# Four single output-projection tiles of a hybrid transformer layer stand at the ends of odd steps instead of even ones

## The chip, the cores and the metric

The kernel runs on one core of a Trainium2 chip. The metric is the device time of one execution in microseconds (us), and the time of a kernel is the median over its runs. The profile is one further execution, recorded by the hardware profiler. Engines are named as in the profile: PE is TensorE, DVE is VectorE, ACT is ScalarE, POOL is GpSimd, SP is SyncE.

## The reference

The input is 4 sequences of 512 positions and 512 channels. Four residual layers follow one another: attention A, a feed-forward block, attention B, and the feed-forward block again.

```python
x = x + attn_a(layernorm(x))   # 32 heads of 16, clip, q/k layer norm, ALiBi, causal
x = x + ffn(layernorm(x))      # 4-bit weights, silu(gate) * up, width 1376
x = x + attn_b(layernorm(x))   # 32 heads of 16, biases, causal
x = x + ffn(layernorm(x))

# an attention, per sequence and head
scores = q @ k.T * scale (+ slope * (key position - query position))
probs  = softmax(where(causal, scores, -inf))
out    = concat_heads(probs @ v) @ Wout.T      # (512, 512) @ (512, 512)
```

## The kernel before

Both attentions are built by the same function `attention`, called with `is_b` false and then true. It works through the B = 4 sequences ("batches" b = 0 to 3) as one software pipeline. The 32 heads form 16 pairs and 8 quads. Each batch has 18 steps (s = 0 to 17), and after the last batch there are 3 more steps. In step s (up to 15) the scores of head pair s are computed for their row maxima (the S tiles, line L627, read by DVE at L921 in steps 4 to 11 and at L925 in the others). In the same step the transposed scores of pair s-3 are computed (the T tiles, L637), whose exponentials ACT takes (L791). A step has three parts, 0, 1 and 2, and each part computes one S and one T tile for each of two heads. Ahead of the products PE puts causal masks into the banks (L611; L603 for the S tiles of pairs that DVE does not mask).

The rest of a batch's work hangs in the steps at fixed places, all written out by hand. In odd steps PE turns the q rows of the next quad at the start of part 0 and its k rows in part 1 (L576), and begins a product of probabilities and values (L654) in part 2. In even steps from 6 on it finishes that product in part 0 (L654), turns q with its maxima in part 1 (L576) and turns the product in part 2 (L664). DVE then divides that by the row sums in `normalise_out`: a reciprocal, L931, and a multiply into `attn`, L937. DVE does so between its maxima of part 1 and of part 2. DVE also takes layer-norm statistics at the end of steps 6 to 9 (L150), aggregates them at the end of step 9, and normalises at the end of step 11 (L162). In steps 12 to 15 the normalised rows are turned (L189), and ACT and DVE split them into a high and a low half (L184, L178). In steps 16 and 17 the next batch is projected.

The output projection of batch b-1 is done inside the steps of batch b. In steps 3 and 4 its four row tiles are turned (L671) and copied by ACT into `o_t` (L804). Then four times one row tile is multiplied by the output weights (`output`, L681: 4 products of 128x128 by 128x512, in fp32). DVE adds the result to the residual `x` (`add_out`, L946) as the last thing of its step. The last batch has no steps behind it, so its four outputs stand in the tail. In all, 24 of the 32 output tiles (3 batches, 4 tiles, 2 attentions) stand inside steps.

Every engine takes its instructions in the order in which they are written. Two resources of PSUM tie the engines together. Six banks form one ring, the slots: projections, S tiles, T tiles and output tiles take the next slot in turn, and PE waits before the write until the user six places back has been read (`take`). One more bank, `TURN_BANK`, holds all turned tiles one after another. PE waits until the last one has been read (`take_turn`): by an ACT copy for q, k and attn, by `normalise_out` for the values.

The change alters the function `sent(b, s)`, which says which output tile stands at the end of which step. Three places ask it: the list of slot users, PE's step, and DVE's step. In PE's step it is asked behind the products of part 2, so the next instructions of PE are the masks of the next step's part 0. After an even step these are followed by `turn_q`, and after an odd step by the product with the values (tiles 1 to 3).

Of the kernel before, what the change touches and what calls it, by code (L numbers as in the profile page):

```python
# [33 lines left out]
def program(nc, a, out):  # L34
    ctx = ExitStack()
    with ctx:
# [191 lines left out]
        def attention(is_b, w_out, biases, slopes, bias_out, broadcasts, tables):  # L228
# [132 lines left out]
                return (b - 1, QUADS - 2 + s // 2) if b >= 1 and s in (0, 2) else None  # L361

            def sent(b, s):
                return (b - 1, s // 2 - 2) if b >= 1 and s in (4, 6, 8, 10) else None

            def masked_by_vector(p):
                return 4 <= p < 12
# [4 lines left out]
            def slot_uses():  # L372
                uses = [("project", 0, u) for u in range(12)]
                for b, s in ALL_STEPS:
                    p, turned = scored(b, s), turning(b, s)
                    for part in range(3):
                        if s >= PAIRS and b + 1 < B and part < 2:
                            uses += [("project", b + 1, 4 * (s - PAIRS) + 2 * part + half) for half in range(2)]
                        for h in range(2):
                            if p is not None:  # L380
                                uses.append(("S", b, head_unit(p, part, h)))
                            if turned is not None:
                                uses.append(("T", turned[0], head_unit(turned[1], part, h)))
                    if s == STEPS - 1 and b + 1 < B:
                        uses += [("project", b + 1, u) for u in range(8, 12)]
                    if sent(b, s) is not None:
                        uses.append(("out",) + sent(b, s))
                return uses + [("out", B - 1, i) for i in range(NT)]
# [42 lines left out]
            with nc.Block() as block:  # L431
# [69 lines left out]
                def _(pe):  # L501
# [183 lines left out]
                    def step(b, s):  # L685
# [35 lines left out]
                        if sent(b, s) is not None:  # L721
                            output(b - 1, (sent(b, s)[1],))
# [925 lines left out]
```

How the kernel before makes its waits and increments, by code:

```python
        def hold(engine, semaphore, value):  # L93
            engine.wait_ge(semaphore, value)
            engine.sem_inc(waits_over, 1)
# [12 lines left out]
        def weight_scale(dve, n, undo, stat, allmax, scale):  # L109
            dve.tensor_reduce(rmax, chunk_max[:, 0:n], AX.X, ALU.max).then_inc(stat, 1)
            dve.wait_ge(allmax, 1)
            dve.tensor_scalar(gmax, gmax, 1e-30, None, ALU.max).then_inc(stat, 1)
            dve.wait_ge(stat, 2)
            dve.reciprocal(scale, gmax).then_inc(stat, 1)
            dve.tensor_scalar(undo, gmax, 1.0 / (W_TOP * X_SCALE), None, ALU.mult).then_inc(stat, 1)
            dve.wait_ge(stat, 4)
            dve.tensor_scalar(scale, scale, W_TOP, None, ALU.mult).then_inc(stat, 1)
            dve.wait_ge(stat, 5)
# [32 lines left out]
            def aggregate(self, dve, q):  # L152
                hold(dve, self.stats, q * NT + NT)
                for i in range(NT):
                    dve.bn_aggr(self.mv[:, i, :], self.raw[:, i, :]).then_inc(self.aggr, 1)
                dve.wait_ge(self.aggr, q * NT + NT)
                dve.tensor_scalar(self.var, self.mv[:, :, 1], EPS, None, ALU.add).then_inc(self.eps, 1)
# [1 line left out]
            def scale(self, dve, q, i):  # L159
                if i == 0:
                    dve.wait_ge(self.inv, q + 1)
                dve.tensor_scalar(self.xn[:, i, :], self.rows(q, i), self.mv[:, i, 0:1],
                                  self.rstd[:, i:i + 1], ALU.subtract, ALU.mult).then_inc(self.xn_ready, 1)
```

## Time and profile before

| | us |
|---|---|
| median of 3 runs | 2009.8 |
| the runs | 2009.27 to 2014.1 |
| profiled execution, its own time | 2013.4 |
| span of its trace | 2011.6 |
| PE busy | 1868.5 (93%) |
| DVE busy | 932.1 (46%) |
| ACT busy | 814.0 (40%) |
| POOL busy | 145.6 (7%) |

The share is busy time over the span. PE's matmuls are pipelined, so neighbouring instructions overlap in the records, and the distance from start to start is the better measure of what one costs. Idle time is given in brackets in a timeline row, with the instruction that ended it.

### The profile page before, as it was taken

What the parts mean: (1) busy time and instruction counts of PE and PEld (TensorE: products, weight loads), DVE (VectorE), ACT (ScalarE), POOL (GpSimd) and SP (SyncE); (2) the same over time, 40 slices, a digit from 0 to 9 for tenths busy, and PEclk for the clock granted to TensorE, in tenths of its full rate; (3) what the DMA queues carried; (4) which work ended last, traced back from release to release, by engine and by line L of the source; (5) the groups of instructions that cost most, each with busy time, mean ns of one, the idle gap of its engine ahead of it and who ended that gap; (6) DMA issues with size and microseconds to landing.
All of it is one profiled execution on the core that took longest, in us unless ns stands there. A gap on an engine that the chain in (4) does not pass through costs nothing. (4 is left out here: it accounts for less than half of the span.)

```text
span 2011.6 us, 31249 instructions
## 1 busy us (share of the span) xinstructions
PE 1868.5 (93%) x12737; PEld 984.1 (49%) x12737; DVE 932.1 (46%) x2459; ACT 814.0 (40%) x1472; POOL 145.6 (7%) x157
## 2 busy tenths in 40 slices
PE   6999999999999999999988999998999999999998
PEld 2444444444444446556544444444444444565564
DVE  6864464455355244344317605624542562443332
ACT  3554454455445432222325534544453554322221
POOL 2000000000000031011030100100000000210000
PEclk8999999999999999999999999999999999999999
DMA  5000000000000242000010000000000013300000
GB/s 187 18 1 1 1 1 2 1 1 1 1 1 27 44 131 75 1 1 0 1 32 1 1 1 1 1 1 1 1 1 1 1 33 75 107 22 1 22 21 22
DMA packets 47102, 42.37 MB, mean 21 GB/s; under 512 B 14512, under 2 KB 35504, under 8 KB 46704
## 3 DMA queue, kind: packets, MB, share of 16 engines
q1 hardware_dynamic: 46960, 40.36, 6.9%
q8 instruction: 103, 1.69, 0.3%
q14 instruction: 39, 0.32, 0.1%
HBM read 35.31 MB, written 5.05 MB: 20 GB/s over the span
## 5 line engine op out<-in xcount | busy, mean ns | idle before, releaser
L791 ACT ACTIVATE probs<-banks 128x512 f32<-128x512 f32 (+1 forms) x768 | 362.1, 523 | 246.3 <-PE banks L637 246.2
L627 PE MATMUL banks<-k_t,scaled_out 31*128 31x512 f32 (+3 forms) x2048 | 384.1, 470 | 0.0
L637 PE MATMUL banks<-q,k_t 32*128 32x512 f32 (+3 forms) x2048 | 384.1, 470 | 0.0
L925 DVE TENSOR_REDUCE qp<-banks 128x1 f32<-128x512 f32 (+3 forms) x512 | 220.3, 483 | 300.7 <-PE banks L627 300.6
L921 DVE CUSTOM_DVE_ANT_0 banks<-banks,tri 128x512 f32<-128x512 f32 (+3 forms) x512 | 239.0, 518 | 128.0 <-PE banks L627 128.0
L1319 PE MATMUL banks<-x_hi,gu 128*128 128x512 f16 (+1 forms) x704 | 268.5, 381 | 0.0
L1319 PE MATMUL banks<-x_lo,gu 128*128 128x512 f16 (+1 forms) x704 | 266.8, 379 | 0.0
L611 PE MATMUL banks<-tri_t,ident_b 128*128 128x128 bf16 (+1 forms) x768 | 181.7, 242 | 28.6 <-DVE qp L921 24.9
L627 PEld LDWEIGHTS banks<-k_t,scaled_out 31*128 31x128 f32 x2048 | 168.0, 184 | 78.0 <-issue 21.4
L1487 DVE SCALAR_TENSOR_TENSOR hid<-banks,scale_gu,hid 128x512 f32<-128x512 f32 (+1 forms) x88 | 65.9, 748 | 248.2 <-PE banks L1325 244.1
L637 PEld LDWEIGHTS banks<-q,k_t 32*128 32x128 f32 x2048 | 168.0, 184 | 12.1 <-issue 5.4
L654 PE MATMUL banks<-probs,v_aug 128*32 128x512 f32 (+3 forms) x2048 | 163.9, 438 | 1.5 <-ACT probs L791 1.5
L611 PEld LDWEIGHTS banks<-tri_t,ident_b 128*128 128x128 bf16 x768 | 74.2, 97 | 174.0 <-DVE qp L921 82.2
L569 PE MATMUL banks<-qkv_hi,x_hi 128*128 128x512 f16 x368 | 140.8, 382 | 14.2 <-DVE x_lo L178 8.5
L1338 PE MATMUL banks<-dn,h_hi 128*128 128x512 f32 (+1 forms) x352 | 140.0, 398 | 6.2 <-DVE h_lo L1494 6.2
L569 PE MATMUL banks<-qkv_hi,x_lo 128*128 128x512 f16 x368 | 140.3, 381 | 0.0
L569 PE MATMUL banks<-qkv_lo,x_hi 128*128 128x512 f16 x368 | 140.2, 381 | 0.0
L1397 ACT ACTIVATE hid<-banks,scale_gu 128x512 f32<-128x512 f32 (+1 forms) x88 | 60.5, 687 | 195.8 <-PE banks L1325 195.1
L1338 PE MATMUL banks<-dn,h_lo 128*128 128x512 f32 (+1 forms) x352 | 138.3, 393 | 0.0
L1405 ACT CAST h_hi<-hid 128x512 fp32r<-128x512 f32 (+1 forms) x88 | 54.5, 619 | 179.1 <-DVE hid L1487 179.1
L1319 PEld LDWEIGHTS banks<-x_hi,gu 128*128 128x128 f16 (+1 forms) x704 | 70.2, 100 | 104.1 <-issue 42.0
L681 PE MATMUL banks<-wo,o_t 128*128 128x512 f32 x256 | 118.5, 607 | 0.0
(170 smaller groups left out, 2245.2 us busy)
## 6 DMA issues: line engine op xcount, KB each, us to landing
wide<-in_gate_q_t SPq DMA_DIRECT2D x20, 256.0 KB, 3.1
wide<-in_up_q_t SPq DMA_DIRECT2D x20, 256.0 KB, 3.5
wide<-in_down_q_t SPq DMA_DIRECT2D x20, 256.0 KB, 4.2
x<-in_Wqkv_t SPq DMA_DIRECT2D x4, 768.0 KB, 9.1
x<-in_x SPq DMA_DIRECT2D x1, 3072.0 KB, 11.2
out<-x SPq DMA_DIRECT2D x3, 1024.0 KB, 4.3
wide<-gate_up_b_parts SPq DMA_DIRECT2D x8, 352.0 KB, 5.6
x<-in_x SPq DMA_DIRECT2D x1, 1024.0 KB, 5.7
```

What stands on the lines that cost most here:

```text
L569: t = pe.matmul(dst, xs[:, k, i * P:(i + 1) * P], ws[:, k, g * D:(g + 1) * D], start=(n == 0), stop=(n == 3 * NK - 1))
L611: pe.matmul(dst, ident_b[:], tri_t[:] if part == 1 else tri_t[:, 0, :], start=True, stop=False, skip_group_check=True)
L627: t = pe.matmul(dst[:, o:o + w], q1[r:r + ROWS_S, n % 2, i * P:(i + 1) * P], k_t[r:r + ROWS_S, n % 3, 0:w], start=(masked_by_vector(p) and ...
L637: t = pe.matmul(dst[:, o:o + w], k_t[r:r + ROWS_T, n % 3, j * P:(j + 1) * P], q2[r:r + ROWS_T, n % 2, S - w:S], start=False, stop=last, sk ...
L654: t = pe.matmul(PV_BANK[h * HW:(h + 1) * HW, S - w:S], v_aug[:, j, 4 * n + h, :], probs[:, ring, h % 2, OFFSET[j]:OFFSET[j] + w], start=(j ...
L681: t = pe.matmul(dst, o_t[:, i, k * P:(k + 1) * P], wo[:, k, :], start=(k == 0), stop=(k == NK - 1))
L791: act.activation(probs[:, (b * PAIRS + p) % 3, h, o:o + w], room(("T", b, head_unit(p, part, h)))[:, 0:w], ACT.Exp).then_inc(p_ready, 1)
L921: t = dve.tensor_tensor_reduce(out=src[:, o:o + w], in0=src[:, o:o + w], in1=tri[:, S - w:S], scale=-1.0, scalar=BIG, op0=ALU.add, op1=ALU ...
L925: t = dve.tensor_reduce(top, src[:, o:o + w], AX.X, ALU.max, negate=True)
L1319: pe.matmul(dst[0:w, :], gu[:, c, g, k, 0:w], xs[:, k, :], start=(k == 0 and xs is x_hi), stop=False)
L1338: pe.matmul(bank[i][:], hs[0:w, s, i * P:(i + 1) * P], dn[0:w, c, :], start=(c == 0 and hs is h_hi), stop=False)
L1487: dve.scalar_tensor_tensor(out=hid[0:w, s, :], in0=ring(("u", b, c))[0:w, :], scalar=scale_gu[0:w, 1, c:c + 1], in1=hid[0:w, s, :], op0=AL ...
```

## The change

The four tiles of the batch before stand at the ends of steps 5, 7, 9 and 11, and no longer at the ends of 4, 6, 8 and 10. Tile i goes from step 4 + 2i to step 5 + 2i, on PE, on DVE and in the list of slot users alike. The turning of `attn` and its copies stay in steps 3 and 4. No instruction is added or removed. Batch 0, which has no batch before it, keeps its steps as they are.

```diff
             def sent(b, s):
-                return (b - 1, s // 2 - 2) if b >= 1 and s in (4, 6, 8, 10) else None
+                return (b - 1, s // 2 - 2) if b >= 1 and s in (5, 7, 9, 11) else None
```

## Rows read from the trace of the kernel before

**Rows 1.** Page of the profile: busy time and share of the span.

```profile
PE 1868.5 (93%) x12737; PEld 984.1 (49%) x12737; DVE 932.1 (46%) x2459; ACT 814.0 (40%) x1472; POOL 145.6 (7%) x157
```

**Rows 2.** Waits of PE, whole span: total us, times, longest.

```profile
PE banks L611 <- DVE qp L921: 24.9, 90, 1.4
...
PE banks L576 <- DVE attn L937: 6.6, 18, 0.6
```

**Rows 3.** Windows by step, attention A, from the first maximum on: busy (count), PEclk, DMA.

```profile
92.88:99.14 6.26, 5.42 (x51) 3.04 (x52) 4.90 (x19) 4.28 (x8) 0.00 (x0) 1.00 0.01 4
99.14:106.14 7.00, 6.79 (x75) 3.14 (x76) 4.46 (x17) 4.08 (x8) 0.00 (x0) 1.00 0.00 0
...
420.78:430.07 9.29, 8.74 (x59) 4.49 (x60) 5.60 (x21) 4.28 (x8) 0.00 (x0) 1.00 0.01 2
```

**Rows 4.** Timeline of PE, end of step 6 of batch 0, no output.

```profile
96.49 0.37 PE L627 MATMUL banks<-k_t,scaled_out 31*128 31x256 f32 x1
...
96.82 0.23 PE L611 MATMUL banks<-tri_t,ident_b 128*128 128x128 bf16 x1
97.34 0.66 PE L576 MATMUL banks<-ident,qp 128*128 128x128 f32 x4 [0.30 <-DVE attn L937]
...
97.99 0.69 PE L627 MATMUL banks<-k_t,scaled_out 31*128 31x512 f32 x1
```

**Rows 5.** Timeline of PE, end of step 8 of batch 2, with an output.

```profile
440.69 0.37 PE L627 MATMUL banks<-k_t,scaled_out 31*128 31x256 f32 x1
...
441.01 3.70 PE L681 MATMUL banks<-wo,o_t 128*128 128x512 f32 x8
444.55 0.22 PE L611 MATMUL banks<-tri_t,ident_b 128*128 128x128 bf16 x1
...
445.19 0.69 PE L627 MATMUL banks<-k_t,scaled_out 31*128 31x512 f32 x1
```

**Rows 6.** Timeline of DVE, end of step 6 of batch 0.

```profile
96.86 0.42 DVE L937 TENSOR_TENSOR attn<-banks,stats 128x256 f32<-128x256 f32 x1
```

**Rows 7.** Timeline of DVE over the end of step 8 of batch 2.

```profile
444.75 0.69 DVE L946 TENSOR_TENSOR x<-banks,x 128x512 f32<-128x512 f32 x1 [1.94 <-PE banks L681]
446.35 0.70 DVE L921 CUSTOM_DVE_ANT_0 banks<-banks,tri 128x512 f32<-128x512 f32 x1 [0.91 <-PE banks L627]
```

**Rows 8.** Timeline of PE, end of step 7 of batch 0 and start of 8.

```profile
102.91 0.37 PE L627 MATMUL banks<-k_t,scaled_out 31*128 31x256 f32 x1
...
103.23 0.23 PE L611 MATMUL banks<-tri_t,ident_b 128*128 128x128 bf16 x1
103.39 0.53 PE L654 MATMUL banks<-probs,v_aug 128*32 128x384 f32 x4
```

**Rows 9.** Timeline of DVE, start of step 8 of batch 0.

```profile
106.14 0.70 DVE L921 CUSTOM_DVE_ANT_0 banks<-banks,tri 128x512 f32<-128x512 f32 x1 [1.41 <-PE banks L627]
```

**Rows 10.** Timeline of DVE, end of step 11 of batch 3.

```profile
635.32 1.91 DVE L162 TENSOR_SCALAR xn<-x,norm_stats 128x512 f32<-128x512 f32 x4
```

**Rows 11.** Timelines of PE, ends of step 4: batch 0 (83.61), batch 3 (575.89).

```profile
83.61 0.37 PE L627 MATMUL banks<-k_t,scaled_out 31*128 31x256 f32 x1
...
84.73 0.69 PE L627 MATMUL banks<-k_t,scaled_out 31*128 31x512 f32 x1
...
575.89 0.37 PE L627 MATMUL banks<-k_t,scaled_out 31*128 31x256 f32 x1
...
580.40 0.69 PE L627 MATMUL banks<-k_t,scaled_out 31*128 31x512 f32 x1
```

**Rows 12.** Timeline of ACT, step 4 of batch 3.

```profile
575.50 0.59 ACT L804 COPY o_t<-banks 128x512 f32<-128x512 f32 x1
```

**Rows 13.** Windows of step 12 (batches 0, 1), attention A: last but two is PEclk.

```profile
132.79:142.42 9.63, 7.80 (x61) 4.30 (x62) 4.64 (x11) 4.87 (x9) 0.00 (x0) 0.84 0.01 2
301.98:310.23 8.25, 6.42 (x61) 3.81 (x62) 4.64 (x11) 4.88 (x9) 0.00 (x0) 1.00 0.00 1
```

**Rows 14.** Waits of PE, steps 6 to 11 of batch 0, attention A (89 to 131).

```profile
PE banks L611 <- DVE qp L921: 2.3, 9, 0.3
```

## The prediction

> **What bounds the kernel now.** I read the page first. PE is busy for 93% of the span, and of the others DVE is the busiest with 46% [rows 1]. So what PE executes sets the time, and a change of order can only add or remove the moments in which PE stands still. The second view is therefore the list of PE's waits. Two of its entries concern the steps that are changed [rows 2]: the mask matmul L611 waits for DVE's maxima L921 (90 times, 24.9 us), and the turn L576 waits for DVE's L937 (18 times, 6.6 us). The second entry matters here. L937 is the last part of `normalise_out`, which frees `TURN_BANK`, and the next user of that bank is `turn_q` at the start of an odd step.
>
> The third view is the length of single steps. From here on I count from the first maximum of one step to that of the next. Batch 0 gives what the change needs: the same steps without any output. Its steps 6 and 7 last 6.26 and 7.00 us. Step 6 of batch 2, with the output at its end, lasts 9.29 [rows 3]. I found 9.28 to 9.29 for all steps 6, 8 and 10 of batches 1 to 3, and 7.00 for their steps 7 and 9 (step 11, which hands over to another kind of step, has 7.11). The pattern is steady to 0.01 us, so one boundary of each kind may stand for all.
>
> The fourth view is the timeline at those boundaries, and it says what an output really costs where it stands now. Step 6 of batch 0 has none: from the last L627 of the step (96.49) to the first L627 of step 7 (97.99) it takes 1.50 us, and in it the turn starts at 97.34 after 0.30 us of recorded waiting for L937 [rows 4]. With an output the same distance is 445.19 - 440.69 = 4.50 us, without any wait [rows 5]. So the output adds 3.00 us to an even step. PE's own work for it is longer: from the start of L681 to that of the mask behind it, 444.55 - 441.01 = 3.54 us [rows 5]. The mask starts 0.32 to 0.33 us after the last L627 where no output stands [rows 4], and the output does too [rows 5], so 3.54 is the net price of the products. The missing 0.54 us are time in which PE would otherwise have stood still or got going again behind the wait: `normalise_out` (L937 ends at 96.86 + 0.42 = 97.28 [rows 6]) frees the turn bank 0.46 us after the mask L611 has started (96.82 [rows 4]), and the output covers all of that.
>
> **The change part by part.** Nothing is added or removed, neither instruction nor DMA. 24 outputs move by one step, and with each moves its add on DVE. No SP or POOL instruction moves.
>
> (a) Outputs taken from the ends of steps 6, 8 and 10: 3 places, 3 batches, 2 attentions, 18 in all. The cover of the turn wait is gone. Each of these steps should become what it is in batch 0 and give back 3.00 us by the timeline [rows 4, 5], or 9.29 - 6.26 = 3.03 by the step length [rows 3]. The second contains the rounding of two steps, so I use 3.01.
>
> (b) Outputs put at the ends of steps 7, 9 and 11, again 18. The question is whether PE would stand still there without them. The trace says no: the mask follows the last L627 by 0.32 us and the product with the values follows at 103.39, with no wait in brackets [rows 8]. That product reads probabilities that ACT finished earlier, and it writes its own bank. DVE is idle for 1.41 us before the next step's maximum [rows 9], so no backlog is waiting to be worked off. The output thus costs its full 3.54 us.
> The add on DVE is 0.69 us [rows 7]. It starts when the output ends, and the next maximum can't come before masks, the product with the values and the products of part 0 are through, which is later than in today's place, where 0.91 us of idle time are already left [rows 7]. In step 11 the four normalisations stand ahead of the add on DVE. They end at 635.32 + 1.91 = 637.23 [rows 10], while the output would occupy PE for 3.54 us from about 0.3 us after the last products of the step, to 638.0, so the add is not late. The output's slot is needed again by the sixth user behind it, in part 1 of the next step, well after the add.
> Net per output of this kind: 3.54 - 3.01 = 0.53 us. Times 18: 9.5 us.
>
> (c) The output taken from step 4 and put at the end of step 5: 1 place, 3 batches, 2 attentions, 6 in all. No `normalise_out` stands in step 4, so the turn has nothing to wait for on that account. In batch 0 the boundary takes 84.73 - 83.61 = 1.12 us, in batch 3 with the output 580.40 - 575.89 = 4.51 [rows 11], so it gives back 3.39. The ACT copy of the last turned `attn` tile ends at 575.50 + 0.59 = 576.09 [rows 12], before a mask 0.32 us behind the last L627 could start, so the next turn is not held up by it. Net 3.54 - 3.39 = 0.15 us, times 6: 0.9 us.
>
> The sum is 9.5 + 0.9 = 10.4 us. It is made against the profiled execution (2013.4, its span of 2011.6 and 1.8 around it) and gives 2023.8 for a like execution. That one lies 3.6 us above the median of the runs, 2009.8. The steps concerned don't differ between executions by anything that the trace shows, so I add the sum to the median: 2020.2 us.
>
> The bounds of the unknowns. For (a), the exposed wait is worth at least the 0.30 us in brackets [rows 4] and at most the 0.54 us of the two distances. I take 0.53 because start to start counts what the matmul behind a wait loses too. The low end is 18 x 0.30 = 5.4 us. For (b), the lower bound of an output is the 3.00 that it costs in even steps, which would need a hidden wait that the rows don't show. The upper bound is 3.70, the recorded duration [rows 5], or 2.9 us more in 18. For (c), between 0 and the 0.54 of the other kind: 0 to 3.2 us.
>
> **The clock.** At the end of step 12 the next turn waits for the low half L178, once in each of the 8 batches, and that stays so. Behind three of them the granted clock fell to the lower level, 1.2 GHz, for a while. Step 12 of batch 0 has 0.84 as its mean and lasts 9.63 us, where that of batch 1, at 1.00, lasts 8.25 [rows 13], so one such drop costs 1.4 us. The eight waits are alike in length, so the trace gives no reason why three fell and five didn't. After the change all later steps stand at other times, and two fewer to five more may fall: -2.8 to +7 us in one execution. That is an uncertainty, not a term.
> The Trainium skill ("TensorE: Matmul & The Clock Gate", section on a second failure mode by cycling through PSUM banks) says that frequent small idles between groups of matmuls can make the clock swing between its levels. Steps 6 to 11 of batch 0 already have the waits that the change exposes, and their clock is 1.00 [rows 3]. So here the trace speaks against it. By that rule each pair of steps could add a drop, and the sum would be the one of rival 3 below.
>
> **The rivals.**
> 1. The exposed wait costs only its recorded 0.30 us and step 4 nothing: 2009.8 + 5.4 = 2015.2, within 0.3% (6.0 us, which is also about what a measurement of this kernel tells from no change). For it: the bracket in the wait row. Against it: the step lengths of batch 0 [rows 3]. 8%.
> 2. The output in the odd step covers another wait. An even step still has two waits of L611 for DVE and an odd one has one (together 2.3 / 3 = 0.76 us a pair in batch 0 [rows 14]). If the later output gave DVE the room to be done with them, a pair would save up to 0.76, or 18 x 0.76 = 13.7 us, which turns +10.4 into -3.3: 2006.5, faster. The point from which it decides is 0.53 us a pair. Against it: DVE is idle before its first maximum in every such step, with an output or without [rows 7, 9], so these waits come from work that starts within the step. 3%.
> 3. The exposed waits let the clock fall in the changed steps, at 1.4 us for each of 18 pairs: 25 us on top, 2045. Against it: the clock of 1.00 in batch 0 [rows 3]. 3%.
> 4. The forecast: every step without an output as in batch 0, every output 3.54. 86%.
>
> **How the numbers follow.** The forecast is 2020.2. Its own range with the clock's share and the bounds above is 2016 to 2025. Reaching down to rival 1 halfway gives 2015.5 to 2025, with rivals 2 and 3 left out. Slower by over 0.3% (above 2015.8): the forecast less the 3% in which fewer drops and the low bounds meet, and rival 3, so 0.86. Within 0.3%: rival 1 and those 3%, 0.11. Faster: 0.03.
>
> **What the changed profile would show.** Steps 6, 8 and 10 of batches 1 to 3 last 6.27 us, and steps 7 and 9 last 10.54. The wait of L576 for L937 goes from 18 to 36 times and grows by about 5.4 us, while L611 for L921 keeps its 90 and 24.9. The distance at the end of step 4 is 1.12 us. PE's busy time hardly moves, and DVE's add shows no wait of its own kind except for L681. The prediction is wrong if an odd step with an output lasts clearly under 10.5 us, if the turn does not wait in batches 1 to 3, or if the granted clock leaves 1.00 in steps 6 to 11.

## The result and the profile after

The changed kernel takes 2028.57 us (median of 4 runs, 2027.5 to 2031.39), the kernel before 2011.95 us in the runs beside it (4 runs, 2009.27 to 2015.43). The ratio is 1.0084, with a 95% interval of [1.0062, 1.0105]. It is slower by 16.6 us, where 10.4 were forecast, and it lies outside the range of 2015.5 to 2025. Run again beside other kernels on one chip, it took 2027.98 us against 2012.88 (1.0078 [1.0062, 1.0093]).

The profiled execution took 2028.29 us, its span is 2026.5 us, 14.9 more than before. The page, then the waits of PE over the whole span (total us, times, longest us):

```profile
PE 1878.4 (93%) x12737; PEld 986.6 (49%) x12737; DVE 932.4 (46%) x2459; ACT 815.0 (40%) x1472; POOL 145.4 (7%) x157
```

```profile
PE banks L611 <- DVE qp L921: 24.9, 90, 1.4
...
PE banks L576 <- DVE attn L937: 11.9, 36, 0.6
...
PE banks L576 <- DVE x_lo L178: 10.4, 8, 1.3
```

The wait for L937 has gone from 18 to 36 times and from 6.6 to 11.9 us, and that for L921 is what it was [rows 2]. PE is also busy for 9.9 us more [rows 1] with the same instructions. A part of that lies in the changed steps: steps 6 and 7 together show 5.42 + 10.32 = 15.74 us of busy time where [rows 3] has 8.74 + 6.79 = 15.53, so 0.21 us in each of 18 pairs, and 16.11 in steps 4 and 5 where the trace before has 15.97, or 4.6 us in all. The other 5.3 us lie outside these steps. The windows of steps 4 to 7 and of step 11 of batch 2 in attention A (length, then busy us and count of PE, PEld, DVE, ACT, POOL, then the granted clock, the DMA share and GB/s):

```profile
406.56:413.71 7.15, 5.80 (x55) 3.30 (x54) 3.91 (x18) 5.25 (x10) 0.00 (x0) 1.00 0.01 3
413.71:424.23 10.52, 10.31 (x83) 4.58 (x84) 4.60 (x17) 4.09 (x8) 0.00 (x0) 1.00 0.00 0
424.23:430.50 6.27, 5.42 (x51) 3.05 (x52) 4.90 (x19) 4.29 (x8) 0.00 (x0) 1.00 0.01 3
430.50:441.03 10.53, 10.32 (x83) 4.59 (x84) 5.16 (x18) 4.09 (x8) 0.00 (x0) 1.00 0.00 0
464.10:474.73 10.63, 10.42 (x85) 4.69 (x85) 6.37 (x21) 4.09 (x8) 0.00 (x0) 1.00 0.01 2
```

These lengths are the forecast ones: 6.27 for an even step without its output, and 10.53 for an odd step with one (forecast 10.54). Step 4 lasts 7.15 where it lasted 10.52. They repeat to 0.01 us in every batch (step 4 is 1.07 shorter in attention B, before and after). Steps 4 to 11 of one batch are 1.7 us longer than before, which makes 10.2 us in six. The timeline shows where. PE at the end of step 6, which now has no output, and at the end of step 7, which has one:

```profile
427.85 0.37 PE L627 MATMUL banks<-k_t,scaled_out 31*128 31x256 f32 x1
...
428.18 0.23 PE L611 MATMUL banks<-tri_t,ident_b 128*128 128x128 bf16 x1
428.70 0.66 PE L576 MATMUL banks<-ident,qp 128*128 128x128 f32 x4 [0.29 <-DVE attn L937]
...
429.35 0.69 PE L627 MATMUL banks<-k_t,scaled_out 31*128 31x512 f32 x1
...
434.59 3.70 PE L681 MATMUL banks<-wo,o_t 128*128 128x512 f32 x8
438.13 0.22 PE L611 MATMUL banks<-tri_t,ident_b 128*128 128x128 bf16 x1
```

From L627 to L627 it is 1.50 us again, as in [rows 4], where [rows 5] has 4.50 with the output, and the output takes 438.13 - 434.59 = 3.54 us in its new place. The add on DVE is not late even in step 11, behind the normalisations, as this timeline of DVE shows:

```profile
469.91 0.99 DVE L162 TENSOR_SCALAR xn<-x,norm_stats 128x512 f32<-128x512 f32 x2
471.92 0.69 DVE L946 TENSOR_TENSOR x<-banks,x 128x512 f32<-128x512 f32 x1 [1.01 <-PE banks L681]
474.73 1.29 DVE L925 TENSOR_REDUCE qp<-banks 128x1 f32<-128x512 f32 x2 [2.12 <-PE banks L627]
```

What is left of the 14.9 us lies outside the changed steps, where the clock is granted. These are the windows of step 12, attention A batches 0 to 3 and attention B batches 0 to 3, with the same columns:

```profile
132.89:142.47 9.58, 7.75 (x61) 4.25 (x62) 4.65 (x11) 4.88 (x9) 0.00 (x0) 0.85 0.01 2
303.76:313.52 9.76, 7.93 (x61) 4.44 (x62) 4.65 (x12) 4.88 (x9) 0.00 (x0) 0.83 0.00 1
474.73:484.47 9.74, 7.91 (x61) 4.45 (x62) 4.65 (x11) 4.88 (x9) 0.00 (x0) 0.82 0.00 0
645.68:653.94 8.26, 6.43 (x61) 3.82 (x62) 4.65 (x11) 4.88 (x9) 0.00 (x0) 1.00 0.00 0
1135.50:1143.76 8.26, 6.43 (x61) 3.82 (x62) 4.65 (x12) 4.70 (x9) 4.74 (x4) 1.00 0.00 0
1304.89:1313.14 8.25, 6.43 (x61) 3.81 (x62) 4.64 (x11) 4.70 (x9) 1.22 (x1) 1.00 0.00 0
1474.27:1483.80 9.53, 7.70 (x61) 4.21 (x62) 4.65 (x12) 4.70 (x9) 1.22 (x1) 0.85 0.01 2
1645.05:1654.69 9.64, 7.82 (x61) 4.32 (x62) 4.65 (x11) 4.70 (x9) 0.00 (x0) 0.84 0.01 2
```

Before the change they were, next to the two of [rows 13] (0.84 and 1.00), batches 2 and 3 of attention A and 0 and 1 of attention B; batches 2 and 3 of attention B had 1.00 too:

```profile
469.75:478.01 8.26, 6.43 (x61) 3.83 (x62) 4.65 (x12) 4.87 (x9) 0.00 (x0) 1.00 0.00 0
637.53:646.75 9.22, 7.39 (x61) 4.02 (x62) 4.64 (x11) 4.88 (x9) 0.00 (x0) 0.88 0.00 0
1128.69:1137.65 8.96, 7.13 (x61) 3.79 (x62) 4.65 (x11) 4.69 (x9) 4.73 (x4) 0.91 0.00 0
1297.79:1306.05 8.26, 6.43 (x61) 3.83 (x62) 4.65 (x12) 4.69 (x9) 4.73 (x4) 1.00 0.00 0
```

In five of the eight the clock falls to 1.2 GHz behind the 1.30 us wait for L178, where it did so in three before. Each fall costs 1.4 to 1.5 us in steps 12 and 13 together. Two more falls are 2.9 us. The last stretch, behind the steps of attention B, is 1.6 us longer and has one fall more: this is its window, and the same stretch of the kernel before (1677 to 1693) has a clock of 1.00.

```profile
1690.00:1706.00 16.00, 13.29 (x68) 6.88 (x69) 1.54 (x4) 2.63 (x6) 0.00 (x0) 0.89 0.00 1
```

Together 10.2 + 2.9 + 1.6 = 14.7 of the 14.9.

Look also at how far the steps 12 lie apart. From 303.76 to 474.73 it is 170.97 us, and a fall is followed by a fall. Without a fall the distance is 169.39 (1135.50 to 1304.89). Before the change it was 169.1 to 169.2 after a fall (from 132.79 to 301.98 in [rows 13], and from 1128.69 to 1297.79) and 167.8 otherwise (from 301.98 to 469.75), and there no fall was followed by another within an attention. That gave the question for the experiments: are the extra falls chance, or do they follow from the new length of a batch? Each count of falls below comes from the one profiled execution of its kernel, while the times are medians of several runs.

### The profile page after: what moved, and what is told of

It reads as the page before. It is cut to its first block and busy times, and to the rows that moved or that the text cites. A ratio compares the mean times of both kernels' runs of the same rounds, so it can differ in the third digit from the quotient of the medians.

```text
span 2026.5 us, 31249 instructions
## 1 busy us (share of the span) xinstructions
PE 1878.4 (93%) x12737; PEld 986.6 (49%) x12737; DVE 932.4 (46%) x2459; ACT 815.0 (40%) x1472; POOL 145.4 (7%) x157
## 5 line engine op out<-in xcount | busy, mean ns | idle before, releaser
L627 PE MATMUL banks<-k_t,scaled_out 31*128 31x512 f32 (+3 forms) x2048 | 386.2, 472 | 0.0
L921 DVE CUSTOM_DVE_ANT_0 banks<-banks,tri 128x512 f32<-128x512 f32 (+3 forms) x512 | 239.0, 519 | 136.9 <-PE banks L627 136.9
L627 PEld LDWEIGHTS banks<-k_t,scaled_out 31*128 31x128 f32 x2048 | 168.6, 184 | 77.6 <-issue 19.7
```

What stands on the lines that cost most here:

```text
L627: t = pe.matmul(dst[:, o:o + w], q1[r:r + ROWS_S, n % 2, i * P:(i + 1) * P], k_t[r:r + ROWS_S, n % 3, 0:w], start=(masked_by_vector(p) and ...
L921: t = dve.tensor_tensor_reduce(out=src[:, o:o + w], in0=src[:, o:o + w], in1=tri[:, S - w:S], scale=-1.0, scalar=BIG, op0=ALU.add, op1=ALU ...
```

## The experiments

All of them were run in 5 rounds beside the kernel before. "By steps" is the sum of the step lengths read in the profiles, always against the kernel before, and "measured" is the difference of the medians. They were run in three groups, with medians of the kernel before of 2012.28 (20 runs), 2012.88 (9) and 2013.11 (15).

**Only tile 0 moves, from step 4 to 5.**

```diff
-                return (b - 1, s // 2 - 2) if b >= 1 and s in (4, 6, 8, 10) else None
+                at = {5: 0, 6: 1, 8: 2, 10: 3}
+                return (b - 1, at[s]) if b >= 1 and s in at else None
```

> Only tile 0 moves, from step 4 to step 5; the others stay at 6, 8 and 10. Theory 'lost cover': no normalise_out stands in step 4, so the move costs 0.15 us in each of 6 batches, +0.9 us; step 4 shortens by 3.37 to 3.39 us and step 5 becomes 10.53. Rival 'an odd step is a bad place in itself' (all 24 moves cost alike, 10.2 / 24 = 0.43 us): +2.6 us. The clock's falls may add or take away 1.4 us each.

Measured: 2013.54 us, 1.0007 [0.9996, 1.0017], +1.3 us. Steps 4 and 5 of batch 2 became 7.14 and 10.52 us (10.52 and 7.00 before), so by steps it is +0.14 x 6 = 0.8 us. The move is nearly free, as forecast. The rival, by which all moves cost alike (+2.6), would need step 5 to be longer than it is. The times alone do not tell the two apart, since the interval reaches from -0.8 to +3.4 us.

**Only tile 3 moves, from step 10 to 11.**

```diff
+                at = {4: 0, 6: 1, 8: 2, 11: 3}
```

> Only tile 3 moves, from step 10 to step 11. Theory 'lost cover': step 10 becomes 6.27 us with the 0.3 us wait of L576 for L937, step 11 becomes 10.64, net +0.52 us in each of 6 batches, +3.1 us, and the wait L576 <- L937 rises from 18 to 24 times. Rival 'all moves cost alike': +2.6 us. Each fall of the clock more or fewer is 1.4 us on top.

Measured: 2017.60 us, 1.003 [1.0018, 1.0041], +5.3 us. By steps +3.1 us, and the wait for L937 comes 24 times. The windows of steps 10 and 11, batch 2:

```profile
453.93:460.20 6.27, 5.42 (x51) 3.05 (x52) 4.36 (x18) 4.28 (x8) 0.41 (x1) 1.00 0.01 3
460.20:470.84 10.64, 10.43 (x85) 4.70 (x86) 6.38 (x22) 4.08 (x8) 0.00 (x0) 1.00 0.01 2
```

The steps are right. The measured time is 2.2 us above them, and four of the eight waits of step 12 were followed by a fall in its profile. So some excess shows for a shift of 0.52 us already, though one or two falls more or less could make it up.

**The old order with batches 1.7 us longer.** This is the test that tells most. The changed kernel's batch length is given to the kernel before, without its order.

```diff
                             dst = take(("out", b, i))
                             pe.wait_ge(a_t_ready, b * NT + i + 1)
+                            if b < B - 1 and i == 0:
+                                for _ in range(2):
+                                    pe.matmul(dst, o_t[:, i, 0:P], wo[:, 0, :], start=True, stop=True)
```

> The order is that of the kernel before, and the first product of the tile in step 4 is computed three times instead of once (its value is the same), which makes step 4 of batches 1 to 3 longer by 2 x 0.85 = 1.71 us: the same lengthening per batch as in the changed kernel, without any lost cover. Theory 'what the prediction missed is where the clock falls': 6 x 1.71 = +10.2 us plus the falls that the changed kernel has too, in all +13 to +16 us, with five falls behind the waits of step 12 as there. Rival 'the falls are not tied to position': +10.2 us and on average three falls as in the kernel before. Rival 'the odd steps cost more than their rows show': +10.2 us here and the excess stays with the changed kernel alone. The wait L576 <- L937 stays at 18 times in both.

Measured: 2029.29 us, 1.0088 [1.0075, 1.0102], +17.0 us, where the added work is 1.72 x 6 = 10.3 us by steps. That is the changed kernel's time, with 18 waits for L937 and not 36. So the excess appears without any change in the order of the tiles, by the lengthening of the batch alone. The windows of step 12 of batches 0 to 3, attention A, show the falls:

```profile
131.01:139.95 8.94, 7.11 (x61) 3.80 (x62) 4.65 (x11) 4.87 (x9) 0.00 (x0) 0.91 0.01 2
301.94:311.11 9.17, 7.34 (x61) 3.98 (x62) 4.65 (x11) 4.87 (x9) 0.00 (x0) 0.89 0.00 1
472.90:482.28 9.38, 7.55 (x61) 4.08 (x62) 4.65 (x11) 4.87 (x9) 0.00 (x0) 0.87 0.00 0
643.82:653.44 9.62, 7.79 (x61) 4.29 (x62) 4.65 (x12) 4.87 (x9) 0.00 (x0) 0.84 0.00 0
```

The four of attention B look the same. All eight waits are followed by a fall, at distances of 170.93, 170.96 and 170.92 us. The low clock itself begins at 309.1 and again at 479.8, 170.7 us apart, so the wait slides by only 0.2 to 0.3 us against it from batch to batch. I had expected five falls. Five more than before would be about 7.3 us, and the measured excess is 6.7. The executions also differ elsewhere: from 19 to 31 us the mean clock is 0.57 in the profiles of the kernel before and of the changed one, and 1.00 in this one, whose first wait of step 12 ends 1.8 us earlier.

**Half of that shift.** The same edit with one extra product.

> The order of the kernel before with the first product of tile 0 computed twice: batches 1 to 3 get 0.85 us each, half of the shift of the changed kernel, 5.1 us of work in all. Theory 'it is the match between the length of a batch and the falls': 168.6 us from wait to wait (170.0 after a fall) comes nearer to the 170.7 us at which falls repeat, so the falls should rise somewhat, +6 to +9 us. Rival 'the excess grows in proportion to the work' (6.6 us on 10.2): +8.4 us; rival 'no excess': +5.1.

Measured: 2020.68 us, 1.0041 [1.0029, 1.0054], +7.6 us for 0.86 x 6 = 5.2 us by steps, and five falls of eight. The excess is 2.4 us. The time lies inside the range of the theory, but the rival of a proportional excess gave 8.4, and this run alone does not tell them apart. The next one does.

**The changed kernel with batches another 1.7 us longer.** The edit of two extra products, in the changed kernel.

> The changed kernel, with the first product of tile 0 computed three times instead of once: batches 1 to 3 get another 2 x 0.85 = 1.71 us each, 10.2 us of work in all. Theory 'the excess comes from where the clock falls': the falls of one wait were followed by a fall at the same wait 170.7 us later, which the distance of 169.4 + 1.4 us between the waits allows; with 171.1 us (172.5 after a fall) that match is broken, falls go back to about three of eight, and the kernel costs less than its added work: +10.2 - 1.4 x 2 to 5, so +3 to +8 against the changed kernel. Rival 'more work, more of everything': +10.2 or more.

Measured: 2032.47 us, 1.0093 [1.0076, 1.011] against the kernel before, and only 4.5 us above the changed kernel beside it (2027.98), for 10.3 us of added work. By steps it is +20.5 us, measured +19.6, so the excess is gone. Its first windows of step 12:

```profile
132.56:142.33 9.77, 7.94 (x61) 4.44 (x62) 4.65 (x11) 4.87 (x9) 0.00 (x0) 0.83 0.01 2
305.26:313.52 8.26, 6.43 (x61) 3.82 (x62) 4.65 (x11) 4.87 (x9) 0.00 (x0) 1.00 0.00 1
476.45:485.58 9.13, 7.30 (x61) 3.94 (x62) 4.66 (x12) 4.87 (x9) 0.00 (x0) 0.90 0.00 0
649.09:657.35 8.26, 6.43 (x61) 3.82 (x62) 4.65 (x11) 4.88 (x9) 0.00 (x0) 1.00 0.00 0
```

After a fall the next wait comes 172.7 us later and is not followed by one. The falls are three of eight again. More work gave fewer falls. That had been forecast from the theory of position, and the rival by which more work brings more of everything is refuted.

**The changed kernel once more, beside it.**

> The changed kernel once more, beside the next three on one chip. Both theories: about 2029 us, +16 to +17 against the kernel before, with five or six falls of the clock behind the waits of step 12. If its excess over the 10.2 us of the steps were an accident of few runs: about 2022.

Measured: 2027.98 us, +15.1 us. Seven of eight waits are followed by a fall in this execution, the first is not. Its windows of steps 12, batches 0 to 2 of attention A:

```profile
132.16:140.42 8.26, 6.43 (x61) 3.82 (x62) 4.65 (x11) 4.87 (x9) 0.00 (x0) 1.00 0.01 2
301.65:310.87 9.22, 7.39 (x61) 4.02 (x62) 4.65 (x11) 4.87 (x9) 0.00 (x0) 0.88 0.00 1
472.53:481.95 9.42, 7.59 (x61) 4.08 (x62) 4.65 (x11) 4.87 (x9) 0.00 (x0) 0.86 0.00 0
```

**Filling the exposed wait.** In the changed kernel one product that nobody reads is put where the outputs stood.

```diff
                         if sent(b, s) is not None:
                             output(b - 1, (sent(b, s)[1],))
+                        if b >= 1 and s in (6, 8, 10):
+                            pe.matmul(PV_BANK[:], o_t[:, 0, 0:P], wo[:, 0, :], start=True, stop=True,
+                                      skip_group_check=True)
```

> The changed kernel with one product of 128x128 by 128x512 (0.85 us on PE), whose result nobody reads, at the ends of steps 6, 8 and 10 of batches 1 to 3, where the outputs stood: 18 in all, 15.4 us of PE's work. Theory 'lost cover': it fills the wait for L937 and costs only 0.85 - 0.53 = 0.32 us each, +5.8 us against the changed kernel apart from the falls of the clock, and L576 waits for L937 18 times again. Rival 'the wait is an artefact of the records and the odd steps are dear for another reason': +15.4 us, 36 waits.

Measured: 2031.19 us, 1.0091 [1.0075, 1.0107], +3.2 us against the changed kernel. The wait for L937 comes 18 times. Step 6 of batch 2:

```profile
422.09:428.81 6.72, 6.17 (x53) 3.35 (x54) 4.91 (x20) 4.27 (x8) 0.00 (x0) 1.00 0.01 2
```

PE is busy for 0.75 us more than in 6.27 (5.42 to 6.17), and the step is 0.45 longer. That is 0.13 more than I expected for a product. By steps the kernel is 10.2 + 18 x 0.45 = 18.3 us slower than before, and 18.3 were measured. So the wait is real and fillable, and the loss of its cover is what an even step's output costs when it leaves. It also means that this kernel has no excess beyond its steps, although it keeps the changed order. Its batch is 170.7 to 170.8 us without a fall (172.2 with one). In attention A of its profile none of the four waits was followed by a fall, and in attention B the first one alone. So at 170.7 to 170.8 us the absence of a fall repeated as a fall does at this distance in the other kernels. What decides whether the first wait has one is not shown.

**The last output in front of the long wait.** In the changed kernel tile 3 goes on to step 12.

```diff
+                at = {5: 0, 7: 1, 9: 2, 12: 3}
```

> The changed kernel with the last of the four tiles at the end of step 12 in place of 11. By the step lengths of the runs so far, step 11 goes from 10.64 to 7.11 and step 12 from 8.26 to 10.18, -1.61 us in each of 6 batches, -9.7 us against the changed kernel. Theory 'the excess over the 10.2 us comes from falls of the clock behind the waits of step 12': those waits are gone in batches 1 to 3, so of the 2.6 to 5.6 us that the changed kernel pays for falls more than before, all go: -9.7 - 4 to 6, or -14 to -16, near 2013. Rival 'the excess has another source': -9.7, near 2019.

Measured: 2011.19 us, 0.9989 [0.998, 0.9998], -1.9 us against the kernel before, where the changed kernel had +15.1. By steps it is +0.5 us against the kernel before: three lost covers and one gained. Two of its step 12 windows, batches 0 and 1:

```profile
130.74:139.00 8.26, 6.43 (x61) 3.82 (x62) 4.65 (x11) 4.87 (x9) 0.00 (x0) 1.00 0.01 2
296.69:306.86 10.17, 9.64 (x69) 5.21 (x70) 5.33 (x12) 4.87 (x9) 0.00 (x0) 1.00 0.01 2
```

With an output in it, step 12 is 1.92 us longer instead of 3.54. The wait is covered in batches 1 to 3, and no step 12 of the profile has a fall. The excess goes with the waits, and the rival (2019) is refuted. The level is 2 us under my estimate.

**Better places.** Three kernels put the outputs where waits can be covered: steps 6, 8, 10 and 12, then 8, 10, 12 and 15, and then a mixture.

```diff
+                at = {6: 0, 8: 1, 10: 2, 12: 3}
```

> The four tiles stand at the ends of steps 6, 8, 10 and 12. Steps 6 to 10 stay 9.29 us, step 4 shortens by 3.38, and the output at the end of step 12 takes 3.54 us but covers the 1.30 us wait of L576 for L178. Theory 'an output is worth the wait it covers': per batch 3.54 - 3.38 - 1.3 (or up to 1.5 with the restart) = -1.15 to -1.35, times 6 = -7 to -8 us, and the waits of step 12 in batches 1 to 3, which preceded falls of the clock, are gone: up to two falls fewer than before, -1.4 us each, in all -7 to -11 us. Rival 'the wait of step 12 is only moved by the later add on DVE': no change within 2 us.

Measured: 2002.46 us, 0.9959 [0.9946, 0.9973], -9.8 us. By steps it is 6 x (-3.38 + 1.92) = -8.8. The output in step 12 saves 1.62 us of its 3.54, more than the 1.30 in the wait's bracket, as with the short wait.

```diff
+                at = {8: 0, 10: 1, 12: 2, 15: 3}
```

> The four tiles at the ends of steps 8, 10, 12 and 15, two of them where PE waits longest in a batch: 1.30 us before the turn of step 13, and 1.41 us before the projection in step 16 (both for the low half L178). Theory 'an output is worth the wait it covers': against the kernel with 6, 8, 10 and 12 it gives up 0.53 in step 6 and gains 1.4 to 1.55 in step 15, -0.9 to -1.0 us per batch, -5.5 to -6 us in all, near 1997. Rival 'the add on DVE, now ahead of the clipping of the projections, delays them': 2001 to 2005.

Measured: 1999.63 us, 0.9932 [0.9917, 0.9946], -13.3 us. The stretch from the first maximum of step 15 of batch 1 to that of batch 2, and the same stretch of the kernel before:

```profile
320.12:375.02 54.90, 53.45 (x325) 24.73 (x326) 18.94 (x49) 20.53 (x36) 3.50 (x4) 1.00 0.00 1
324.26:377.31 53.05, 50.18 (x317) 23.21 (x318) 18.23 (x48) 20.53 (x36) 3.51 (x4) 1.00 0.00 1
```

The stretch lasted 53.05 without the output, so the output costs 1.85 of its 3.54 there. I expected 1997 and had overlooked that in batch 3 no projection waits behind step 15. The gain by steps is -12.4 us.

```diff
+                at = {8: 0, 10: 1, 12: 2, 15: 3} if b < B - 1 else {6: 0, 8: 1, 10: 2, 12: 3}
```

> The places 8, 10, 12 and 15 in batches 1 and 2, and 6, 8, 10 and 12 in batch 3, behind whose step 15 no projection waits. Against 8, 10, 12 and 15 everywhere, batch 3 gives up 3.54 us in step 15 and pays 3.02 in step 6, -0.5 us in each attention, -1.0 us in all: near 1998.5. Rival: no difference (the end of batch 3 has a wait too that the output covered).

Measured: 1995.89 us, 0.9925 [0.9911, 0.9938], -17.2 us. It beats both kernels. Its interval overlaps that of the one above, so the last step of 1 us is not shown by the times. By steps it is -13.4 us. The other 3.8 us are not accounted for by step lengths; the mean granted clock of its five runs is 0.993 against 0.992 in the kernel before beside it, so fewer falls are the likely part of it, but that was not separated.

## Why the prediction was wrong

**(a) and (b), the moved outputs.** These terms were right. An even step gave back 3.01 to 3.02 us, an odd step took 3.53, and PE did not stand still behind it. The net of 0.51 to 0.52 per output against 0.53 is the wait for L937 plus what the next matmul loses behind it, and the filled kernel shows it as fillable. Only the remark that PE's busy time would hardly move was wrong: it grew by 9.9 us, about half of it in the changed steps.

**(c), step 4.** This term was right too: 0.15 forecast, 7.15 + 10.52 - 10.52 - 7.00 = 0.15 in the profile. The sum for the steps holds: 10.4 us against 10.2.

**The clock.** This is the step that failed. I wrote that two fewer to five more falls were "an uncertainty, not a term", and that the trace gave no reason why three waits were followed by a fall and five not. There is one, and it lies in the distances from one such wait to the next. Take every step 12 of an attention whose wait was followed by a fall, and ask for the next batch. In the two profiles of the changed kernel and in the old order with the same length, it came 170.8 to 171.0 us later (169.4 to 169.5 plus 1.4 to 1.5 for the fall itself) and had a fall too in 14 of 15 cases. With the half shift (170.0 to 170.2 us) it was 3 of 4. At 169.1 to 169.7 us (kernel before, only tile 0, only tile 3) and at 172.2 to 172.7 (changed kernel lengthened or filled) it was none of 12. As the cost of a fall is part of the distance, a first fall keeps the rest in step. So a term put at nothing was one of 4.9 to 6.4 us, worked out as the measured +15.1 and +16.6 less the 10.2 of the steps.

The granted clock of all the runs, and not only of the profiled ones, agrees. Its mean is 0.992 in the 44 runs of the kernel before beside the experiments, 0.987 in the nine of the changed kernel, 0.989 with the old order and the same shift, 0.990 with half of it, 0.992 with twice the shift, and 0.993 with tile 3 in step 12. The low clock itself also stands where the waits are: in the thirteen profiles 41 falls begin between 0.3 us before and 1.0 us after the end of a wait of step 12.

The Trainium skill ("TensorE: Matmul & The Clock Gate", section "What's actually happening") says that the chip watches TensorE's activity in a rhythm of its own, which doesn't start anew with the kernel, so that the point at which the clock changes varies between runs of one kernel. The traces agree: the changed kernel's two profiles differ in the first wait (0.85 in one, 1.00 in the other), and have five and seven falls. In both, falls that follow one another begin 170.7 us apart, while the waits are 170.8 to 171.0 apart. Why the falls repeat at just this distance stays open.

**The base.** I added the sum to the median of three runs, 2009.8. With more runs the kernel before has 2012 to 2013, since its own number of falls varies. That put the forecast of the time 2 to 3 us too low, but not that of the difference.

**The range.** The clock's share alone gave up to +7 us, which is 2027, and I ended the range at 2025. With the base at 2012 and the clock's +7 the upper end would have been above 2029, and 2028.6 inside.

**The rivals.** Rival 1 (0.30 us a wait) is refuted by the step lengths, rival 2 (another wait covered) by the 90 unchanged waits for L921. Rival 3 looked for falls in the changed steps. The clock is 1.00 there, before and after. Its mechanism was near to what happened, but at the wrong place: the extra falls came behind a longer wait, which the change only shifts.

## What to carry to other kernels

Where work of the engine that bounds the kernel can stand in several places, put it in front of that engine's longest waits. Here an output tile cost 3.54 us behind an odd step, 3.00 in front of a short wait, and 1.9 in front of the two longest ones. Read the value of such a place from start to start, in a batch that lacks the work, and not from the wait's bracket, which showed 0.30 of 0.52 and 1.30 of 1.62.
Where a wait recurs at a fixed distance and is sometimes followed by a fall of the clock, compare that distance before and after a change, the fall's own cost included. Here a constant shift of 1.7 us per batch turned three falls into eight, and one of 3.4 us gave three again. What removed the falls in every batch where it was done was to cover the wait.

## What the runs showed of the hardware

TensorE's clock fell to its lower level behind a single wait of 1.30 us, in a step in which PE was busy for 6.43 of 8.26 us, and it cost 1.4 to 1.5 us each time. The same waits, moved by 0 to 3.4 us per batch and otherwise untouched, were followed by 3 (kernel before), 2 (only tile 0, shift of 0.14), 4 (only tile 3, 0.52), 5 (shift of 0.86), 5 and 7 (changed kernel, 1.7), 8 (old order, 1.72), 1 (filled, 3.05) and 3 falls (shift of 3.4) out of 8, each in one execution. In time beyond the steps that is 2.4 us at 0.86, 4.9 to 6.7 at 1.7, 0 at 3.05 and -0.9 at 3.4. So a delay of 10.3 us cost 17.0 in one kernel and 4.5 in another.
